# Lag transforms on sums and differences of lags n and 256 - n, and the first batch's row addition on VectorE

**Trace summary.** How to read it: one execution, slowest core, us unless ns; L and a number is a source line. 1 busy time by engine, 2 the same in 40 slices (tenths; PEclk the granted TensorE clock), 3 DMA queues, 4 the chain that set the end, 5 groups by cost and what they waited for, 6 DMA issues and landing times.

```text
span 2708.4 us, 38028 instructions
## 1 busy us (share of the span) xinstructions
PE 2599.7 (96%) x13312; PEld 1658.5 (61%) x13312; DVE 1820.4 (67%) x4710; ACT 1009.2 (37%) x1778; POOL 2156.1 (80%) x1558
## 2 busy tenths in 40 slices
PE   4999967899999999999999999999999999999999
PEld 3666655566666666666666666666666666654444
DVE  6888879667776677667776677667775677544100
ACT  4788746433344234433344234433332233201000
POOL 5799999788997899888997899878897899655222
PEclk8999988999999999999999999999999999999999
DMA  8399998956786687957796678956775587858953
GB/s 319 102 257 276 268 245 184 267 160 235 246 263 198 201 261 254 267 163 230 249 263 198 201 257 258 267 162 229 245 229 170 203 259 230 201 181 300 272 172 116
DMA packets 550031, 613.41 MB, mean 226 GB/s; under 512 B 322640, under 2 KB 448720, under 8 KB 532176
## 3 DMA queue, kind: packets, MB, share of 16 engines
q1 hardware_dynamic: 549840, 610.99, 75.0%
HBM read 383.35 MB, written 151.00 MB: 197 GB/s over the span
## 4 chain that ended last, share of the span: by engine, by line
PE 79%; POOL 10%; DMA 4%; DVE 3%; issue 2%; SPq 2%; ACT 0%; POOLq 0%; DVEq 0%; ACTq 0%
PE f_ps L814 15%; PE f_ps L816 15%; PE f_ps L818 15%; PE a_ps L740 10%; PE a_ps L698 10%; PE a_ps L779 6%; PE a_ps L794 3%; PE a_ps L795 3%; POOL p_lo L1174 2%; POOL a_zu L1081 1%; POOL a_zv L1081 1%; POOL f_x1p L1081 1%; DMA p_hi_t<-p_hi 1%; POOL a_rows L1081 1%; POOL a_zf L1081 1%
## 5 line engine op out<-in xcount | busy, mean ns | idle before, releaser
L814 PE MATMUL f_ps<-f_whi,f_hhi 128*128 128x512 f16 x2048 | 776.9, 379 | 6.6 <-issue 2.8
L816 PE MATMUL f_ps<-f_wlo,f_hhi 128*128 128x512 f16 x2048 | 776.9, 379 | 0.0
L818 PE MATMUL f_ps<-f_whi,f_hlo 128*128 128x512 f16 x2048 | 776.7, 379 | 0.0
L898 ACT ACTIVATE a_side<-a_ps 128x256 f32<-128x256 f32 (+1 forms) x192 | 87.0, 454 | 1043.2 <-PE a_ps L779 808.0
L740 PE MATMUL a_ps<-a_w_lag,lags 128*128 128x256 f16 x3072 | 356.8, 273 | 2.2 <-DMA a_w_lag<-a_w_row 1.3
L818 PEld LDWEIGHTS f_ps<-f_whi,f_hlo 128*128 128x128 f16 x2048 | 200.6, 98 | 242.0 <-issue 0.8
L816 PEld LDWEIGHTS f_ps<-f_wlo,f_hhi 128*128 128x128 f16 x2048 | 200.5, 98 | 230.5 <-issue 0.6
L740 PEld LDWEIGHTS a_ps<-a_w_lag,lags 128*128 128x128 f16 x3072 | 300.8, 98 | 62.0 <-issue 5.1
L814 PEld LDWEIGHTS f_ps<-f_whi,f_hhi 128*128 128x128 f16 x2048 | 200.5, 98 | 221.3 <-issue 7.2
L1081 POOL TENSOR_TENSOR a_prod<-a_prod,a_tf 128x512 f32<-128x512 f32 x128 | 160.4, 1276 | 166.1 <-DVE a_tf L1208 166.1
L1081 POOL TENSOR_TENSOR a_zv<-a_zv,a_tw 128x512 f32<-128x512 f32 x128 | 183.2, 1450 | 122.7 <-DVE a_tf L1208 122.6
(11 more groups left out here) (133 smaller groups left out, 4993.7 us busy)
## 6 DMA issues: line engine op xcount, KB each, us to landing
f_whi<-whi_scratch SPq DMA_DIRECT2D x128, 512.0 KB, 4.8
f_wlo<-wlo_scratch SPq DMA_DIRECT2D x128, 512.0 KB, 5.6
a_rows<-in_x_dram SPq DMA_DIRECT2D x62, 1024.0 KB, 8.5
vs<-in_ctx_dram SPq DMA_DIRECT2D x64, 512.0 KB, 6.3
xs<-in_x_dram SPq DMA_DIRECT2D x64, 512.0 KB, 6.9
parts_scratch<-a_so SPq DMA_DIRECT2D x64, 512.0 KB, 6.9
x_scratch<-a_rows SPq DMA_DIRECT2D x32, 1024.0 KB, 5.1
f_x1p<-x_scratch SPq DMA_DIRECT2D x32, 1024.0 KB, 6.8
```

Source lines behind the costliest of these rows:

```text
L814: nc.tensor.matmul(f_ps[:, t, :], h_hi[q][:, kq, rows_t], w_hi[u % WR][:, :, kq, :], start=(k == 0), stop=False)
L816: nc.tensor.matmul(f_ps[:, t, :], h_hi[q][:, kq, rows_t], w_lo[u % WR][:, :, kq, :], start=False, stop=False)
L818: mm = nc.tensor.matmul(f_ps[:, t, :], h_lo[q][:, kq, rows_t], w_hi[u % WR][:, :, kq, :], start=False, stop=(k == DB - 1))
L898: return nc.scalar.activation(out, source, ACT.Copy, **how)
```

**Starting point.**

| what | value |
|---|---|
| time, median of 3 runs | 2713.62 us (2708.38 to 2715.58) |
| the profiled execution | 2710.2 us |
| its span | 2708.4 us |
| TensorE (PE) busy | 2599.7 us, 96% |
| GpSimd (POOL) busy | 2156.1 us, 80% |
| VectorE (DVE) busy | 1820.4 us, 67% |
| ScalarE (ACT) busy | 1009.2 us, 37% |
| chain that ended last | PE 79%, POOL 10%, DMA 4%, DVE 3% |

**Computes.**

```python
corr = ifft(fft(q, axis=2) * conj(fft(k, axis=2)), axis=2).real   # 512 lags, per batch and channel
w, idx = top_k(corr, int(2 * log(512)))                           # 12 of 512 lags
w = softmax(w)
out = sum_i w_i * v[min(idx_i + pos, 511)]
x = x + out
x = x + (layernorm(x) @ W.T + bias + sum_e (layernorm(x) @ A_e.T) @ Bf_e.T * coeffs_e * scales_e)
```

**Change tried.** The two lags n and 256 - n have cosines and sines that are equal up to a sign. The change puts them side by side in the order of the lags, and VectorE forms their sum and their difference before the weight rows are scaled; each matrix then reads the sums alone or the differences alone, and the lone lags (0, 128 and the highest frequency) are served by two further small matrices in half of the cases. A call of `lags` has 16 matmuls, where it had 24. For this ScalarE copies half of each kept row (2 x 128 columns) from PSUM to the buffer `side`, and VectorE runs two operations of 2 x 127 columns for each of the two halves of a chunk. Apart from that, for the first batch (windows 9 to 12) the addition of the attention to a row tile goes from GpSimd to VectorE, and ScalarE copies the attention tile to PSUM first.

```diff
@@ transform_matrices
-    lags = np.stack([np.cos(np.outer(lag, cyc)), np.sin(np.outer(lag, cyc)),
-                     np.cos(np.outer(lag, neg)), np.sin(np.outer(lag, neg))])
-    lags[1][:, 0] = -np.cos(np.pi * lag)
-    lags = lags.reshape(4, 2, T, T).transpose(2, 1, 0, 3)
+    lags = np.stack([np.cos(np.outer(sums_at, cyc)), np.sin(np.outer(parts_at, cyc)),
+                     np.cos(np.outer(parts_at, neg)), np.sin(np.outer(sums_at, neg)),
+                     np.zeros((T, T)), np.zeros((T, T))])
+    lags[1][:, 0] = 0
+    lags[1][0, 0] = -1
+    lags[4][0, :] = 1
+    lags[5][:, 0] = -np.cos(np.pi * sums_at)
+    lags = lags.transpose(1, 0, 2)
@@ TensorE
             def lags(pair, h, mm_done):
 
+                sums, differences = 2 * h, 2 * h + 1
                 for k in range(2):
                     for cls in range(2):
-                        for j in range(2):
-                            for constant, part in ((0, 0), (0, 1), (1, 0)):
-                                mm = nc.tensor.matmul(ps[:, pair + k, cls, :], lag_mat[:, constant, j, 2 * cls + k, :],
-                                                      w_lag[:, part, 2 * h + j::TB, :],
-                                                      start=(j == 0 and constant + part == 0),
-                                                      stop=(j == 1 and constant == 1))
+                        main = sums if cls == k else differences
+                        out = ps[:, pair + k, cls, :]
+                        extra = cls == 0
+                        for constant, part in ((0, 0), (0, 1), (1, 0)):
+                            mm = nc.tensor.matmul(out, lag_mat[:, constant, 2 * cls + k, :], w_lag[:, part, main::TB, :],
+                                                  start=(constant + part == 0), stop=(constant == 1 and not extra))
+                        if extra:
+                            other = differences if k == 0 else sums
+                            for part in range(2):
+                                mm = nc.tensor.matmul(out, lag_mat[:, 0, 4 + k, :], w_lag[:, part, other::TB, :],
+                                                      start=False, stop=(part == 1))
                     mm.then_inc(mm_done, 1)
@@ ScalarE
+            def copy_attn(r):
+
+                act.wait_ge(attn_in, 16 * (r + r // TB + 2))
+                at_least(act, lo_done, r)
+                copy(f_ps[:, :, :].rearrange("p a c -> p (a c)"), attn[:, :]).then_inc(attn_copied, 1)
+
+            def copy_far(n):
+                for g in range(SUB):
+                    act.wait_ge(kept, SUB * n + g + 1)
+                    copy(side[:, g, :].rearrange("p (h l) -> p h l", h=2), lags_of(corr[:, g, :])[:, :, 1, :]
+                         ).then_inc(far_copied, 1)
+
             def scale(n):
                 at_least(act, w_turned, 2 * (n - dma_turns(n)))
                 at_least(act, w_dma, 32 * dma_turns(n))
                 for g in range(SUB):
                     act.wait_ge(share_known, SUB * n + g + 1)
+                    act.wait_ge(lags_folded, SUB * n + g + 1)
                     copy(w_row[:, 0, g, :], corr[:, g, :], scale=share[:, g:g + 1]).then_inc(scaled, 1)
@@ ScalarE, the loop over the windows
                 if w + 1 < N:
                     move_upper(w + 1)
+                if r is not None and r < TB:
+                    copy_attn(r)
                 if w < N:
+                    copy_far(w)
                     scale(w)
@@ GpSimd, the loop over the windows
-                if r is not None:
+                if r is not None and r >= TB:
                     add_row(w, r)
@@ VectorE, at the end of choose
                 for g in range(SUB):
                     dve.wait_ge(total_scaled, SUB * n + g + 1)
                     nc.vector.reciprocal(share[:, g:g + 1], total[:, g:g + 1]).then_inc(share_known, 1)
+                for g in range(SUB):
+                    dve.wait_ge(far_copied, SUB * n + g + 1)
+                    by_lag, copied = lags_of(corr[:, g, :]), side[:, g, :].rearrange("p (h l) -> p h l", h=2)
+                    near, far = by_lag[:, :, 0, 1:T], by_lag[:, :, 1, 1:T]
+                    nc.vector.tensor_tensor(far, near, copied[:, :, 1:T], ALU.subtract)
+                    nc.vector.tensor_tensor(near, near, copied[:, :, 1:T], ALU.add).then_inc(lags_folded, 1)
@@ VectorE, row_statistics
+                if r < TB:
+                    dve.wait_ge(rows_in[w % 2], 16 * rows_job(w))
+                    dve.wait_ge(attn_copied, r + 1)
+                    nc.vector.tensor_tensor(rows[w % 2][:, :], rows[w % 2][:, :],
+                                            f_ps[:, :, :].rearrange("p a c -> p (a c)"), ALU.add).then_inc(row_added, 1)
                 dve.wait_ge(row_added, r + 1)
```

More of the change, by code:

```diff
@@ L69, in position_order, with lag_order @@
     return np.concatenate([p, 2 * T - 1 - p, 2 * T + p, L - 1 - p])
+def lag_order():
+    n = np.arange(1, T)
+    return np.concatenate([[T], n, [0], 2 * T - n])
 def transform_matrices():
     half = 2 * T
-    at, lag = np.arange(T) + 0.5, np.arange(half)
+    at, lag = np.arange(T) + 0.5, lag_order()
     even, odd = np.arange(0, T, 2), np.arange(1, T, 2)
@@ L83, in transform_matrices @@
     fold[1][:, 0] = nyquist
-    lags = np.stack([np.cos(np.outer(lag, cyc)), np.sin(np.outer(lag, cyc)),
-                     np.cos(np.outer(lag, neg)), np.sin(np.outer(lag, neg))])
-    lags[1][:, 0] = -np.cos(np.pi * lag)
-    lags = lags.reshape(4, 2, T, T).transpose(2, 1, 0, 3)
+    near = lag[T:].copy()
+    near[1:] = lag[1:T]
+    sums_at, parts_at = lag[:T], near
+    lags = np.stack([np.cos(np.outer(sums_at, cyc)), np.sin(np.outer(parts_at, cyc)),
[6 more added lines that the diff above has]
+    lags = lags.transpose(1, 0, 2)
     high = lags.astype(np.float16)
@@ L100, in transform_matrices, with lags_of @@
             "out": out.transpose(1, 0, 2), "ident": np.eye(T), "ident16": np.eye(T).astype(np.float16)}
+def lags_of(weights):
+    return weights.rearrange("p (h a l) -> p h a l", h=2, a=2)
 def at_least(engine, sem, value):
@@ L164, in __init__ @@
         self.fold = sb("fold", [T, 4, T])
-        self.lags = sb("lags", [T, 2, 2, 4, T], F16)
+        self.lags = sb("lags", [T, 2, 6, T], F16)
         self.inv = sb("inv", [T, 2, 2, 2 * T])
@@ L330, in flow @@
         kept = sem("a_kept")
+        far_copied = sem("a_far_copied")
+        lags_folded = sem("a_lags_folded")
+        attn_copied = sem("f_attn_copied")
         share_known = sem("a_share_known")
@@ L985, in copy_output @@
                 at_least(act, out_moved, n)
-                act.wait_ge(corr_folded, SUB * min(n + 2, N))
+                act.wait_ge(lags_folded, SUB * min(n + 2, N))
                 copy(skew[:, :, :], ps[:, 2:4, 1, :]).then_inc(out_copied, 1)
@@ L1296, in weights_low @@
                     dve.wait_ge(scaled, SUB * n + g + 1)
+                    dve.wait_ge(lags_folded, SUB * n + g + 1)
                     nc.vector.scalar_tensor_tensor(out=w_row[:, 1, g, :], in0=corr[:, g, :], scalar=share[:, g:g + 1],
```

**After the run.** The kernel now needs 1.8% less time.

The changed kernel takes 2663.48 us (median of 4 runs, 2661.45 to 2665.13) where the kernel before takes 2712.13 us: the ratio is 0.9821 with a 95% interval of 0.9804 to 0.9838, so it is faster by about 49 us. The forecast was 2638 us. The profiled execution has a span of 2660.4 us, against 2708.4 us.

The account below looks back on a forecast made before the run. TensorE was taken to bound windows 14 to 63, GpSimd windows 1 to 13. Sum: 2713.6 - 93 (matmuls) - 10 (row additions) + 12 (weight path) + 10 (GpSimd) + 5 (early windows) = about 2638 us, range 2612 to 2675 us.

Parts of the forecast that it names:

- TensorE sets the pace from window 14 to 63: Windows 14 to 63: TensorE busy for all of a 37.4 us stretch, its lag matmuls hardly waiting for anything.
- the moved row addition: First batch: four row additions of 4.51 us each leave GpSimd; 10 us of the 18 counted as gain.
- the matmuls' term: 16 of 48 lag matmuls fewer per chunk, 800 in 50 windows at 0.116 us each: 93 us gained.
- Fewer matmuls bring nothing before window 14: Windows 1 to 13: GpSimd is the full engine, 37.01 us of 37.4, so fewer matmuls gain nothing there.
- where the forecast had 5: Early windows: they get longer, 5 us lost in all.
- the path from the kept rows to the turned weights: One copy and four VectorE operations add some 2 us; about 0.5 us lost in each row-tile window, 12 us.
- no room for four such windows in a row: Row-tile windows: GpSimd, busy 36.9 us, has no room in windows shortened by 1.8 us; 10 us lost.
- The forecast's worst case: GpSimd and weight path bind in every window, 93 us given back, 2 us extra in 64: about 2740 us; slower 0.04.

**Why the prediction was right, and where its steps were off.**

**The main cause is TensorE's shorter list.** The forecast said that TensorE sets the pace from window 14 to 63 (a window is one pass of the main loop), so that 16 lag matmuls fewer in each chunk shorten each of those windows by their own time. That is what happened: these windows went from 38.05 to 36.30 us in the median, with TensorE busy throughout, and the lag transforms alone, with the row addition left on GpSimd, took 2649.6 us, 0.9779 of the time before. With the two losses below mended as well, the kernel took 2625.0 us, some 85 us under the kernel before; the matmuls account for 87 us.

The measured time lies 25 us over the forecast of 2638 us. Nearly all of that is two terms: the moved row addition, with 10 us of gain forecast and 10 us of loss measured, and the matmuls, at 93 us where 87 came.

**The size of the matmuls' term was a little off.** I took 0.116 us for a matmul, the busy time of the group divided by its count, and so 93 us for 800. The windows shrank by 1.75 us for 16, 0.109 us each, or 87 us for 50 windows. The busy time of a run of matmuls divided by their number is not their step: 24 of them in a run are busy for 23 steps of 0.109 us and the whole of the last one (0.273 us), 2.78 us, which is 0.116 us each. The chain of waits before has the step itself, 2.62 us for 24:

```profile
992.43 2.62 PE a_ps L740 x24
```

The Trainium skill, page "TensorE: Matmul & The Clock Gate", section "Wait — 56ns, not 53.3ns?", states columns over 2.4 GHz plus about 2.5 ns from one matmul's start to the next at full clock, which makes an estimate of 109 ns for 256 columns; the trace agrees.

**The gain of the moved row addition had the wrong sign.** The forecast reasoned that GpSimd is the full engine up to window 13 and that 18 us of additions taken from it would bring 10 us. They cost 10 us: moved alone, in the kernel before, they made it 2722.0 us against 2711.7 us; put back on GpSimd in the changed kernel, they brought it from 0.9821 of the time before to 0.9779. GpSimd was relieved indeed (24.9 us busy in window 12), but the work went into a chain with no slack. The chain of waits of window 12 after (start, us, what):

```profile
465.81 1.76 ACT f_ps L925
467.57 0.31 ACT a_side L925
467.90 0.43 DVE a_ps L1339
468.33 0.34 DVE a_ps L1340
...
470.91 2.21 DVE a_rows L1382
473.13 2.47 DVE f_bn L1386 x4
...
476.02 0.69 DVE a_so L1374
476.71 0.61 DVE a_so L1375
...
477.45 3.48 PE a_ps L719 x8
```

ScalarE's copy of the attention tile (1.76 us) stands ahead of the copies of the far lags, VectorE's addition (2.21 us) and the statistics (2.47 us) stand ahead of the output's last step (L1374, L1375), and the next queries' matmuls (L719) wait for that step. With the addition on GpSimd, VectorE goes through the output without having to add first. A part of the loss in this window is the clock: the granted clock was 0.81 there with the addition moved and 0.89 with it put back, and TensorE was busy for 23.1 us with 104 matmuls, against 19.7 us with 105.

**"Fewer matmuls bring nothing before window 14" did not hold, but the net of the early windows did.** The forecast took GpSimd to be the full engine there, from a row with 37.01 us of 37.40 busy; TensorE was busy for 36.74 us in the same row. Window 14 started at 510.7 us in the kernel before and at 513.3 us with the lag transforms alone: 2.6 us later, where the forecast had 5. Behind that stand two larger effects, measured with the row addition moved: 16 matmuls a call instead of 24 brought the start of window 14 from 522.4 to 515.7 us as long as the copies, sums and differences were left out, and with them it was at 526.2 us. These are single executions, and times of one kernel lie up to 8.5 us apart, so the two sizes are rough.

**What is given back in the row windows has about the forecast size, but by another mechanism, so the agreement of the sizes is luck.** The forecast had 12 us for the path from the kept rows to the turned weights, which gets 2 us longer, in every window with a row tile, and 10 us for GpSimd, which has no room for four such windows in a row. The path got 1.3 us longer and cost little: with the copies, sums and differences left out, 19.9 of the 24.1 us of loss stayed. The 24.1 us sit in one window of eight, the second with a row tile. There GpSimd, whose work did not shrink with the window, ends its row addition at 18.0 us after the correlation instead of 14.7, and the store of the row tile, which waits for it, holds back the transposes of the weights behind it in SyncE's list. With the transposes moved ahead of the store and of the attention load in those six windows alone, the kernel took 2634.6 us and they were 36.3 us each. GpSimd full was the right suspicion; that it would act through the order of the DMA list, I did not see, though the row of the transposes was among those I read. A late addition alone does not cost the time either: in the fourth window with a row tile, where no attention load stands between store and transposes, it ended at 18.3 us (window 28) and TensorE waited for nothing.

What followed the wait made it dearer. The chain of waits of the changed kernel at the end of window 26:

```profile
987.77 8.14 DMA a_w_lag<-a_w_row
...
995.96 0.82 PE a_ps L764 x3
996.78 0.43 PE a_ps L769 x2
997.21 1.28 PE a_ps L764 x6
```

Six lag matmuls take 1.28 us, 0.21 us each and twice their step of 0.109 us. TensorE had stood for 4.3 us, and its granted clock from 995.9 to 999.2 us was 0.51, the level of 1.2 GHz, where it is 1.00 (2.4 GHz) in window 25. A wait of 4.3 us thus made the window 6.1 us longer. In the six windows together TensorE waited for 17.0 us; the other 7.1 of the 24.1 us came after the waits. The clock did not fall each time: after 2.7 us of waiting in window 18 it was 0.50 and the window 4.3 us longer, after 2.8 us in window 34 it stayed at 1.00 and the window was 2.9 us longer.

The Trainium skill, page "Perfetto Trace Analysis", section "Per-instruction lifecycle: what the profiler-reported window actually captures", says that the wait for a semaphore and the movement of a DMA's data lie outside the slice that the profiler shows. The trace agrees: the slice of the transposes in window 26 (from 985.38 us, 6.92 us long) shows neither the 2.4 us for which the ready weight rows waited nor the landing, and both had to be read from what stood ahead of it and behind it.

**The forecast's worst case was added up wrongly.** With the matmuls' gain given back and 2 us more in each of 64 windows it was put at 2740 us, but 2713.6 and 128 are over 2840 us. The forecast does not hang on it, and the case did not come: outside the six windows, the windows from 14 to 62 were 36.3 to 36.9 us.

**What to carry to other kernels.**

When work is taken from the engine that sets the pace, every other engine gets a shorter window: list which of them is nearly full in which window, and what waits for it, also through the in-order list that issues the DMAs. A transfer that is ready should stand ahead of one that waits for the late engine. And an addition that leaves a full engine is a gain only if its new place is not in a chain that TensorE waits for; twice as fast on VectorE (2.28 against 4.51 us), it still cost 10 us here.

**What the runs showed of the hardware that was not expected.**

The issue of two transposes of the same 128 x 1024 fp16 rows took 2.6 us in most windows where no store of a row tile stood ahead of it (2.61 us in window 26 with the transposes moved ahead), 4.3 us right behind the store, and 6.9 us behind the store and the attention load (windows 28 and 26 of the changed kernel). Behind both, TensorE could go on 10.6 us after that issue began (985.38 to 995.96 us). That the transfers in flight cause this is likely, but the runs changed time and order together and do not show it alone.

TensorE's matmuls ran at half their speed for 3 us after a wait of 4.3 us, which added 1.8 us to the wait. After waits of 2.7 to 2.9 us the granted clock fell to 0.50 in three windows (18, 42 and 50) and stayed at 1.00 in one (34), so the length of the wait alone does not tell.
